# Stores waited for by tile, earlier first norms, later normalised tiles and a second transposed product in a three-pass transformer layer

## The edit

Seven edits. The semaphores for stores of v and of the residual signal count each of a chunk's two tiles by itself, and VectorE's second centring moves behind the eviction of v and an elu. GpSimd computes the first chunk's norms before it waits to issue Wq and Wo. The load of `obt` moves to the third chunk. In pass two ScalarE's two normalised tiles come after the last gelu, not after the eleventh and thirteenth bank. The modulation's finish uses one bank (P[7]) twice, between projection products, in place of P[7] and P[3], the bank of the transposes, and its store is issued later. In pass three `pT` has two buffers, and each output tile is stored in two halves after the next tile's transposes.

```diff
-    pT = at("pT", 148, [128, 32, 128], BF16)
+    pT = [at("pT%d" % b, (148, 64)[b], [128, 32, 128], BF16) for b in range(2)]
...
-        return x2_st[c % 4], 32 * (c // 4 + 1)
+        return x2_st[2 * (c % 2) + j], 16 * (c // 2 + 1)
...
             def v_load(c):
-                s.wait_ge(v_st, 32 * (c + 1))
+                for j in range(2):
+                    s.wait_ge(v_st[j], 16 * (c + 1))
...
-                if i > 0:
-                    s.wait_ge(f_d, 2 * i)
+                if i > 1:
+                    s.wait_ge(f_d, 2 * (i - 1))
...
-            wl = ((Wk, "kT", wk_in), (Wv, "vT", wv_in), (Wq, "qT", wq_in), (Wo, "oT", wo_in))
...
+            g.wait_ge(wm_used, 4)
+            w_load(Wk, "kT", wk_in)
+            g.wait_ge(wm_used, 6)
+            w_load(Wv, "vT", wv_in)
...
+                    if c < 0:
+                        g.wait_ge(wk_in, 16)
+                        w_load(Wq, "qT", wq_in)
+                        g.wait_ge(wq_in, 16)
+                        w_load(Wo, "oT", wo_in)
...
-                for m in range(2):
-                    if r == 0 and c == MODC[m] + 2:
-                        t.wait_ge(mod_ev, 2 * m + 6)
                 tr_half(xn2, r).then_inc(ptr_mm, 1)
...
             def ln_center(i):
                 if c >= 4:
-                    v.wait_ge(*x2_stored(c - 4))
+                    v.wait_ge(*x2_stored(c - 4, j))
...
                 v.wait_ge(v_mm, 4 * c + i + 1)
-                if c > 0 and i == 0:
-                    v.wait_ge(v_st, 32 * c)
+                if c > 0 and i % 2 == 0:
+                    v.wait_ge(v_st[j], 16 * c)
...
                 v_evac(c, 0)
+                elu(c, 1)
                 if nxt:
                     ln_center(i1)
-                elu(c, 1)
-                if nxt:
                     ln_scale(i0)
...
-                for m in range(2):
-                    if c == MODC[m] + 1:
-                        mod_finish(m + 1)
                 for u in range(4):
+                    for m in range(2):
+                        if c == MODC[m] + 1 and u % 2 == 0:
+                            mod_finish(m + 1, u // 2)
                     pj_evac(c, u)
...
-                    if 0 < c < NP - 1 and u in (10, 12):
-                        xn2_tile(2 * (c + 1) + (u - 10) // 2)
-                if c == 0:
-                    xn2_tile(2)
-                    xn2_tile(3)
                 if c + 1 < NP:
+                    xn2_tile(2 * (c + 1))
+                    xn2_tile(2 * (c + 1) + 1)
                     for kc in range(KC):
                         evac_p(c + 1, kc)
```

More of the change, by code:

```diff
@@ L205, in build_nc @@
     tr_mm = sem("tr_mm"); ev_out = sem("ev_out")
-    v_mm = sem("v_mm"); v_out = sem("v_out"); v_st = sem("v_st"); vg_in = sem("vg_in")
+    v_mm = sem("v_mm"); v_out = sem("v_out"); v_st = [sem("v_st%d" % j) for j in range(2)]; vg_in = sem("vg_in")
     kq_mm = sem("kq_mm"); kq_act = sem("kq_act"); kq_out = sem("kq_out")
@@ L307, in hbt, with x2_stored @@
         return hb[(c % 4) * 2 + j]
-    def x2_stored(c):
-        return x2_st[c % 4], 32 * (c // 4 + 1)
+    def x2_stored(c, j):
+        return x2_st[2 * (c % 2) + j], 16 * (c // 2 + 1)
     bg = [[] for _ in range(NP)]
@@ L407, in _ @@
             s.dma_start(out=vb[:], in_=dr["vb_r"].partition_broadcast(128)).then_inc(vbob_in, 16)
-            s.dma_start(out=obt[:], in_=dr["ob_r"].partition_broadcast(128)).then_inc(vbob_in, 16)
             for j in range(2):
@@ L414, in x2_load @@
                 c = i // 2
-                s.wait_ge(*x2_stored(c))
+                s.wait_ge(*x2_stored(c, i % 2))
                 if i < 2:
@@ L418, in x2_load @@
                 elif i < 4:
-                    s.wait_ge(*x2_stored(NX - 2))
+                    s.wait_ge(*x2_stored(NX - 2, i % 2))
                 else:
@@ L428, in x2_store @@
                 s.dma_start(out=scr_x2[128 * i:128 * (i + 1), :], in_=hbt(c, j)[:]
-                            ).then_inc(x2_st[c % 4], 16)
+                            ).then_inc(x2_st[2 * (c % 2) + j], 16)
             def v_store(c, j):
@@ L436, in v_store @@
                             in_=Vst[j][:, :].rearrange("t (h e) -> t h e", h=H)
-                            ).then_inc(v_st, 16)
+                            ).then_inc(v_st[j], 16)
             def v_load(c):
-                s.wait_ge(v_st, 32 * (c + 1))
+                for j in range(2):
+                    s.wait_ge(v_st[j], 16 * (c + 1))
                 for j in range(2):
@@ L468, in _ @@
                     v_load(c - 1)
+                if c == 2:
+                    s.dma_start(out=obt[:], in_=dr["ob_r"].partition_broadcast(128)
+                                ).then_inc(vbob_in, 16)
                 if c + 2 < NX:
@@ L569, in x1_load @@
                 else:
-                    s.wait_ge(out_st[i % 4], 16 * (i // 4))
+                    s.wait_ge(out_st[i % 4], 32 * (i // 4))
                 s.dma_start(out=x1r[i % 4][:], in_=scr_x1[128 * i:128 * (i + 1), :]
@@ L582, in _ @@
                     else:
-                        s.wait_ge(*x2_stored(NX - 1))
+                        s.wait_ge(*x2_stored(NX - 1, j))
                     s.dma_start(out=xp[j][:], in_=xtile(2 * c + j)).then_inc(xp_in[j], 16)
@@ L586, in _ @@
                 bg_loads(parts[1])
-                for m in range(2):
-                    if c == MODC[m] + 1:
-                        s.wait_ge(mod_fix, 17 + m)
-                        s.dma_start(out=scr_mod[m:m + 1, :], in_=acc[0:1, :]).then_inc(row_st, 16)
                 if c == NP - 1:
@@ L612, in _ @@
                     bg_loads(parts[pi])
+                    for m in range(2):
+                        if c == MODC[m] + 1 and pi == 5:
+                            s.wait_ge(mod_fix, 17 + m)
+                            s.dma_start(out=scr_mod[m:m + 1, :], in_=acc[0:1, :]
+                                        ).then_inc(row_st, 16)
                     if pi % 2 == 1:
@@ L625, in tr_p4 @@
             def tr_p4(i):
-                if i > 0:
-                    s.wait_ge(f_d, 2 * i)
+                if i > 1:
+                    s.wait_ge(f_d, 2 * (i - 1))
                 for q in range(4):
                     s.wait_ge(f_pq, 4 * i + q + 1)
-                    s.dma_start_transpose(out=pT[:, 8 * q:8 * q + 8, :],
+                    s.dma_start_transpose(out=pT[i % 2][:, 8 * q:8 * q + 8, :],
                                           in_=pqb[:, 1024 * q:1024 * (q + 1)]
@@ L637, in _, with w_load @@
             tr_q(1)
-            for i in range(NT):
-                tr_p4(i)
+            for i in range(NT + 1):
+                if i < NT:
+                    tr_p4(i)
+                if i > 0:
+                    for n in range(2):
+                        s.wait_ge(f_o, 2 * (i - 1) + n + 1)
+                        s.dma_start(out=out[128 * (i - 1):128 * i, 512 * n:512 * (n + 1)],
+                                    in_=x1r[(i - 1) % 4][:, 512 * n:512 * (n + 1)]
+                                    ).then_inc(out_st[(i - 1) % 4], 16)
+                    if i + 3 < NT:
+                        x1_load(i + 3)
                 if i + 2 < NT:
                     tr_q(i + 2)
[L642 to L646, removed]
             for i in range(4):
-                s.wait_ge(out_st[i], 16 * (NT // 4))
+                s.wait_ge(out_st[i], 32 * (NT // 4))
         @block.gpsimd
         def _(g):
-            wl = ((Wk, "kT", wk_in), (Wv, "vT", wv_in), (Wq, "qT", wq_in), (Wo, "oT", wo_in))
[L654 to L660, removed]
-                g.dma_start(out=t[:], in_=dr[nm].rearrange("(k p) m -> p k m", p=128)
-                            ).then_inc(sm_, 16)
+            def w_load(t, nm, done):
+                g.dma_start(out=t[:], in_=dr[nm].rearrange("(k p) m -> p k m", p=128)
+                            ).then_inc(done, 16)
+            g.wait_ge(wm_used, 4)
+            w_load(Wk, "kT", wk_in)
+            g.wait_ge(wm_used, 6)
+            w_load(Wv, "vT", wv_in)
             def rstd(ag, agv, mvt, va_s, vav, vat, rst, rs_s):
@@ L720, in _ @@
                 if c == NX - 1:
-                    g.wait_ge(*x2_stored(NX - 4))
+                    for j in range(2):
+                        g.wait_ge(*x2_stored(NX - 4, j))
                     fca_piece(3)
@@ L956, in _ @@
                                  rhs=ptot[:], start=True, stop=True).then_inc(sum_mm, 1)
[L957 to L963, removed]
-                for u in range(4):
+                for u in range(4):
+                    for m in range(2):
+                        if c == MODC[m] + 1 and u % 2 == 0:
+                            if u == 0:
+                                t.wait_ge(acc_step, 16 * (m + 1))
+                            else:
+                                t.wait_ge(mod_ev, 2 * m + 5)
+                            t.matmul(out=P[7][:], lhsT=onecol[:].broadcast_to((128, 128)),
```

(19 more changed lines are left out.)

## The computation

```python
h = layernorm(x) * (1 + ca) + sa            # sa, ca, ga, sb, cb, gb = silu(c) @ wmod
# attention block on h
xn = layer_norm(h, ln1_w, ln1_b)
q = elu(xn @ q_w.T + q_b) + 1; k = elu(xn @ k_w.T + k_b) + 1; v = xn @ v_w.T + v_b
kv = einsum('bhnd,bhne->bnde', k, v)        # per token, over the 16 heads
attn = einsum('bhnd,bnde->bhne', q, kv) / einsum('bhnd,bnd->bhn', q, k.sum(axis=1))[..., None]
a = h + attn.transpose(0, 2, 1, 3).reshape(B, N, C) @ o_w.T + o_b
a = a + gelu(layer_norm(a, ln2_w, ln2_b) @ fc_w.T + fc_b) @ proj_w.T + proj_b
x = x + ga * a
# ternary-weight FFN, activations quantised by token
h = layernorm(x) * (1 + cb) + sb
p = silu(bitlinear(h, w_gate)) * bitlinear(h, w_up)
x = x + gb * bitlinear(p, w_down)
```

## Where the time went without the edit

| | before |
|---|---|
| time, median of 3 (lowest to highest) | 3095.2 us (3089.33 to 3239.91) |
| the profiled execution's own time | 3098.15 us |
| its span, slowest of 8 cores (lowest core) | 3096.6 us (3080.2) |
| busy: PE / DVE / ACT / POOL | 2902.3 / 1842.3 / 1020.7 / 149.8 us |
| 0 to 89 us: PE busy | 33.95 us |
| 227 to 433 us (pass one): PE busy | 189.38 us |
| 880 to 1673 us (pass two): PE busy | 759.71 us |
| 1680 to 3097 us (pass three): PE busy | 1397.54 us |

### One profiled run, no edit

The page is one execution under the profiler, slowest core; times in us unless marked ns, Lnnn a source line. Parts: engine busy times, 40 slices in busy tenths (PEclk is TensorE's granted clock), DMA queues, the critical chain, the costliest instruction groups (busy, mean ns, idle before and its releaser), DMA issues.

```text
span 3096.6 us, 50614 instructions; the slowest of 8 cores (3080.2 to 3096.6 us)
## 1 busy us (share of the span) xinstructions
PE 2902.3 (94%) x17106; PEld 1613.3 (52%) x17106; DVE 1842.3 (59%) x3112; ACT 1020.7 (33%) x1885; POOL 149.8 (5%) x292
## 2 busy tenths in 40 slices
PE   4799998988999998989999999999999999999998
PEld 1455555555566675556666544444444444444443
DVE  1587777774566666655666365555556555555553
ACT  0555555554233332223333222222222222222221
POOL 0111001010000000000000000000000000000000
PEclk8899999998999999999999999999999999999999
DMA  9677677568665665656666722222222222322222
GB/s 220 134 164 166 157 167 154 123 126 178 220 209 184 192 206 170 196 172 193 209 186 209 238 51 62 58 62 57 47 55 62 62 58 62 62 51 47 61 55 48
DMA packets 500007, 397.31 MB, mean 128 GB/s; under 512 B 353060, under 2 KB 398244, under 8 KB 498472
## 3 DMA queue, kind: packets, MB, share of 16 engines
q1 hardware_dynamic: 489768, 368.89, 43.6%
q0 software_dynamic: 9984, 25.17, 5.8%
HBM read 280.70 MB, written 83.90 MB: 118 GB/s over the span
## 4 chain that ended last, share of the span: by engine, by line
PE 68%; DMA 11%; DVE 7%; issue 5%; SPq 4%; ACT 3%; DVEq 0%; POOL 0%; ACTq 0%; POOLq 0%
PE P L1012 14%; PE P L991 14%; PE P L998 14%; PE P L933 8%; PE P L846 6%; PE P L874 4%; PE P L828 2%; DMA scr_x<-hb 2%; DMA prep<-gT 2%; DMA x2r<-scr_x 2%; PE P L885 2%; DMA prep<-uT 1%; SPq L513 1%; SPq L448 1%; PE P L788 1%
## 5 line engine op out<-in xcount | busy, mean ns | idle before, releaser
L991 PE MATMUL P<-Gw,xqT 128*128 128x512 fp8e4 x2048 | 485.2, 380 | 7.8 <-DMA xqT<-xq 6.1
L933 PE MATMUL P<-PJ,hid 128*128 128x512 bf16 x2048 | 464.5, 386 | 27.9 <-ACT hid L1705 27.9
L998 PE MATMUL P<-Uw,xqT 128*128 128x512 fp8e4 x2048 | 483.8, 379 | 0.0
L1012 PE MATMUL P<-Dw,pT 128*128 128x512 fp8e4 x2048 | 449.9, 381 | 6.1 <-DMA pT<-pqb 6.1
L1736 ACT ACTIVATE sg<-P,gs 128x512 f32<-128x512 f32 x256 | 176.0, 688 | 826.2 <-PE P L991 743.0
L1522 DVE TENSOR_TENSOR pbuf<-sg,P 128x512 f32<-128x512 f32 x256 | 175.3, 685 | 289.5 <-PE P L998 286.3
L933 PEld LDWEIGHTS P<-PJ,hid 128*128 128x128 bf16 x2048 | 201.2, 99 | 272.2 <-issue 49.7
L1705 ACT ACTIVATE hid<-P,fcb_s 128x256 bf16<-128x256 f32 x512 | 210.2, 475 | 377.3 <-PE P L846 363.7
L991 PEld LDWEIGHTS P<-Gw,xqT 128*128 128x128 bf16 x2048 | 200.5, 98 | 251.1 <-issue 10.8
L1012 PEld LDWEIGHTS P<-Dw,pT 128*128 128x128 bf16 x2048 | 200.9, 98 | 250.0 <-issue 10.1
L998 PEld LDWEIGHTS P<-Uw,xqT 128*128 128x128 bf16 x2048 | 200.4, 98 | 241.7 <-issue 0.2
(11 more groups left out here) (121 smaller groups left out, 3038.6 us busy)
## 6 DMA issues: line engine op xcount, KB each, us to landing
prep<-gT SPq DMA_DIRECT2D x128, 256.0 KB, 3.6
prep<-uT SPq DMA_DIRECT2D x128, 256.0 KB, 3.6
prep<-dT SPq DMA_DIRECT2D x128, 256.0 KB, 3.6
xr<-x SPq DMA_DIRECT2D x32, 512.0 KB, 5.3
scr_x<-hb SPq DMA_DIRECT2D x32, 512.0 KB, 3.9
x2r<-scr_x SPq DMA_DIRECT2D x32, 512.0 KB, 6.8
xp<-x SPq DMA_DIRECT2D x32, 512.0 KB, 6.9
scr_x<-xp SPq DMA_DIRECT2D x32, 512.0 KB, 4.6
```

Of the source, the lines that this page charges most:

```text
L933: mm = t.matmul(out=bank[:], lhsT=hid[:, (kc + 16) % 32, 128 * j:128 * (j + 1)], rhs=PJ[:, kc, 512 * n:512 * (n + 1)], start=(kc == first) ...
L991: mm = t.matmul(out=GB[n % 2][:], lhsT=xqT[i % 2][:, kc, :], rhs=Gw[:, kc, 512 * n:512 * (n + 1)], start=(kc == 0), stop=(kc == KC - 1))
L998: mm = t.matmul(out=UB[n % 2][:], lhsT=xqT[i % 2][:, kc, :], rhs=Uw[:, kc, 512 * n:512 * (n + 1)], start=(kc == 0), stop=(kc == KC - 1))
L1012: mm = t.matmul(out=bank[:], lhsT=pT[:, kc, :], rhs=Dw[:, kc, 512 * n:512 * (n + 1)], start=(kc == 0), stop=(kc == 31))
```

## Expected

TensorE, busy 94% of the span, was taken to bound the kernel. Terms of 16 + 29 + 28 + 2 = 75 us, a little less for waits that come back elsewhere, gave 3024 us, range 2988 to 3062 us.

## Measured

Run time went down by 2.4%.

The change took the kernel from 3096.03 us (median of 4) to 3019.88 us (3016.03 to 3025.63, 4 runs): ratio 0.9756, 95% interval 0.9735 to 0.9777, 2.44% or about 76 us less. The forecast was 3024 us. Some executions (here the one of 3239.91 us) fall into a slower state in which the cores of a die show a lower clock; the ratios, and all times further down, leave them out.

What follows compares the result with a forecast made beforehand.

Steps and rivals of the forecast that it cites:

- Pass one: TensorE's twelve waits for the eviction of v, 43.6 us, nearly vanish with stores counted by tile: net 29 us.
- the start: First normalised tiles: norms ahead of Wq bring the first chunk forward about 22 us, net 16 us.
- the giving back: Second chunk's norms, now behind Wq's landing at an estimated 84 us, come about 6 us later than VectorE wants.
- the masked scores: Each chunk: second centring still waits for the late store and the masks follow it, so about 1 us stays.
- the freed eviction: Eviction of v: by tile, and with the second centring moved behind it, TensorE gets its bank at once.
- Pass two: Waits for hid, 27.9 us, and the modulation's finish, 10.3 us: 28 us saved, with the clock lost around them.
- the modulation's finish: TensorE's 10.3 us wait in the second pass, counted with that for hid in a saving of 28 us.
- a later normalised tile: ScalarE's tile behind the last gelu holds up only the transposes, one projection product later; part of 28 us.
- The last pass: Final stage, called already full, with 6.1 us waited for pT: 2 us expected.
- Against slower: Stores, weight loads and background blocks come later than freed engines, waits return, late x2 rows add: 3105 us; slower 0.02.

Runs made afterwards that it cites:

- both ends: Kernel after with GpSimd issuing Wq and Wo before its first norms, and one pT whose transposes wait for the previous tile's product: ratio 0.9788 to the kernel before.

## Review

### Why the prediction was right in its total, and where its terms were off

**The main cause.** VectorE's first centring of a chunk waited until both tiles of an earlier chunk's residual signal were stored, and the eviction of v, which frees a bank that TensorE needs, stood behind it in VectorE's order. VectorE waited 56.3 us for that store in pass one, and TensorE 43.6 us in twelve waits for the eviction; the kernel after has 19.5 us, and 6.4 us in one wait. With the residual waited for by tile and nothing else changed, the kernel before ran at a ratio of 0.9888, 35 us faster, 46% of the whole gain of 76 us. With that wait alone put back in pairs, pass one took 679.2 us against 640 us on the same chip, and the kernel about 25 us more, uncertain by 10. No other part of the change that was put back moved the time by more than about 10 us. Put back one by one, the parts cost about 40 us together (25 for the store's wait, 10 for both ends, and 1 to 2 each for the other three, every one uncertain by 8 to 10), so about half of the 76 us is not assigned to a part by the time; the stages below assign more, from one execution each.

**Pass one: the mechanism was right, its size too small.** The forecast gave 29 us here and 16 us to the start (22 us earlier, 6 given back), 45 us together. Measured were 22.9 us at the first k product and 31.6 us in pass one, in which the giving back lies: 54.5 us. By the trace the two parts of the start were right: 22.9 us, and 6.64 us that VectorE waited for the second chunk's norms, with TensorE 7.4 us idle behind it. By the time their net is not confirmed: with the early norms and the last pass's second buffer both put back, the kernel was only 10 us slower than the kernel after, uncertain by 9, with 5 us of it in the last pass.

The store's wait was worth more than forecast, although a new wait of 11.7 us for the masked scores came up as foreseen (1 us a chunk). The term left out is the clock. The first Wo products of a chunk, right behind the wait for the eviction, and the next ones, before:

```profile
455.38 3.53 PE L828 MATMUL P<-Wo,amid 128*128 128x512 bf16 x8 [3.36 <-DVE Vst L1148]
...
463.96 1.90 PE L828 MATMUL P<-Wo,amid 128*128 128x512 bf16 x8
```

Eight products took 3.53 us behind the wait and 1.90 us without one. Behind the eleven of these waits that the change took away they took 2.95 to 3.57 us, together 15 us more than at 1.90 us each, and that went with the waits. Windows of pass one before and after (us, busy time of each engine, granted clock, DMA share, GB/s):

```profile
250.00:560.00 310.00, 284.21 (x2094) 174.29 (x2096) 236.92 (x374) 169.22 (x368) 32.66 (x76) 0.95 0.71 159
```

```profile
230.00:510.00 280.00, 262.83 (x2026) 168.74 (x2053) 230.23 (x364) 165.52 (x363) 36.54 (x75) 0.99 0.76 174
```

The granted clock rose from 0.95 to 0.99: with a gap of some 3.5 us in each chunk some products run at 1.2 GHz, without it nearly all run at 2.4 GHz. The Trainium skill's page "TensorE: Matmul & The Clock Gate", in the section on the HAM clock gate, says that half clock is the idle state and that activity releases it; the trace agrees with its direction, 0.95 to 0.99 here.

**A slip in the reading of the diff.** The forecast, and the list of edits ahead of it, put the freed eviction down in part to the second centring being moved behind it. It had stood behind it all along; only an elu was moved ahead of the second centring. Put back together with the pairwise wait for v, that cost 4 us of pass one, no more than the cores differ among themselves.

**Pass two: the term was too large.** Forecast 28 us, measured 17.7. The wait for the modulation's finish went as forecast (10.3 to 0.4 us, chunks 8 and 10 from about 65 to 58 us), and came back as 14.2 us when its two banks were put back. The step that failed is that a later normalised tile would hold up only the transposes, behind enough other work. The 27.9 us waited for gelu outputs became 15.6 us waited for the normalised tiles themselves, 8.9 us the longest, and 6.5 us for the sum of weight sizes. Where VectorE has sixteen modulation steps ahead of the tiles' bias, it is late by more than one projection product covers, wherever ScalarE's part stands: the two chunks of that kind took 68 to 70 us after and 69 us before. By the chunks, the modulation's bank gave about 15 us (chunks 8 and 10), and the later tiles 6 us in chunk 1 and nothing in the last chunks. The time shows neither part: with the tiles put back between the gelus the ratio was 0.9758, with the bank put back 0.9762, against 0.9756, though the stages of one execution each were 9 to 18 us longer. Why the time does not follow the stages is not settled.

**The last pass: the term was too small.** Forecast 2 us, measured 9.8, and most of it could have been read from the trace: a wait of 6.1 us for the last tile's transposed input stood there, and the 64 products after it took 16.59 us where 13.81 is usual, with TensorE's granted clock at 0.86 over this stretch. With one buffer put back, in the new order of stores, the pass took 1339.2 us between 1343.8 before and 1334.0 after: about half belongs to the second buffer, and half to the transposes being issued ahead of the output's store.

So the total was right, 3024 us forecast and 3019.88 measured, but partly by luck: a term 10 us too large stood against two that were about 9 and 8 us too small. The sum by stages is 82 us; the time gives 76.

**Against slower.** The feared loss, that freed engines would find loads and stores later, happened in small: 6.64 us behind Wq, and 11.2 us on the slowest core for the first transposed tile of the last pass where 6.1 had been (6.8 to 11.2 over the cores, 4.4 to 6.1 before). It did not cancel the gain.

### What to carry to other kernels

When an engine waits for a store before it overwrites a buffer, count the store per buffer, and look at what stands behind that wait in the engine's order: the price here was paid by a PSUM bank that had nothing to do with the store. A wait of TensorE that names an eviction may be another transfer's, so look at what the evicting engine itself was waiting for just before. And a wait once at the end of a kernel, with the slower products behind it, is a term of its own, even if its share of the span is nothing.

### What the runs showed of the hardware

A short stop of TensorE costs more than itself. Windows around the last products before and after:

```profile
3068.00:3092.00 24.00, 17.31 (x68) 6.92 (x66) 3.34 (x5) 0.00 (x0) 0.00 (x0) 0.86 0.29 66
```

```profile
2982.00:3011.00 29.00, 28.47 (x132) 12.73 (x130) 9.72 (x18) 4.27 (x4) 0.00 (x0) 1.00 0.26 64
```

Behind 6.1 us of standing still the granted clock of the stretch was 0.86, and 64 products took 16.59 us, 2.8 us more than the 13.81 us that they take at 1.00; with the wait cut to 3.6 us they still took 15.67 us. In pass one, eight products behind a wait of 3.36 us took 3.53 us and not 1.90. In these three cases about half as much again as the wait was lost behind it.
